# Projections of the last two groups moved into the periods of a causal attention, and maxima scores of four heads joined in one product

## The chip, the cores and the metric

One Trainium2 chip, one program on its 8 cores (two dies of four). The metric is the device time of one execution in microseconds (us), which is that of the slowest core. Time before: 267.79 us, the median of 3 runs (267.74 to 267.89).

## The reference, cut to what matters

Two layers, each an attention and a mixture of experts, both modulated (a gain, a shift and a gate from a conditioning vector). The change lies in the first layer's attention: causal, 16 heads of 8 features, 512 tokens for each of 4 batches.

```python
q = (x @ Wq).reshape(b, t, h, d) * scale
k = (x @ Wk).reshape(b, t, h, d) * scale
v = (x @ Wv).reshape(b, t, h, d)
dot = jnp.einsum('bqhd,bkhd->bhqk', q, k)
dot = jnp.where(causal[None, None], dot, -jnp.inf)
attn = jax.nn.softmax(dot, axis=-1)
out = jnp.einsum('bhqk,bkhd->bqhd', attn, v).reshape(b, t, h * d)
return out @ Wo
```

Two cores share a batch; in this attention each of them computes all 512 tokens.

## The kernel before

The stage is `add_causal_attention` (line 406). Its 16 heads go in 4 groups of 4, a head padded to 32 rows, so that a group fills the 128 partitions. For each group queries and keys are projected (one product of 512 columns in float32 each, `project_queries`, `project_keys`, lines 480 to 492), rounded by ScalarE and stacked by VectorE: a `scalar_tensor_tensor` puts the rounded part and the rest below each other (lines 714 to 726), so that one product keeps the precision. GpSimd (POOL) then copies the keys of each head into a buffer of its own that is zero elsewhere (`pad_keys`, line 798).

Each score is computed twice. First with queries on the partitions (`scores`, line 500): only the maximum of each row is taken from it (`maximum`, line 728, a reduction straight from PSUM, negated). A unit `s` is one tile of 128 queries for two heads, one bank each, with keys only up to the tile's end (but at least 256 columns), and a product in bfloat16 that adds the causal mask on the diagonal block. 8 units make a group; they alternate between banks 0, 1 and 2, 3, so unit `s` waits for the maximum of unit `s - 2`. PE turns the maxima (`turn_maxima`, line 522, four transposes into bank 7), VectorE adds them into the queries as one more feature (`add_maxima`, line 739). Then the scores come with keys on the partitions (`key_scores`, line 532), already less their maximum. ScalarE takes the exponential (`exp`, line 665), and `values` (line 550) multiplies with the values, which carry a column of ones for the sums. A unit `u` of key scores is one head and one kind of key tiles: kind 0 is tile 0 (512 columns), kind 1 tiles 1 and 3 (384 and 128), kind 2 tile 2 (256). 12 units make a group, alternating between banks 4 and 5; unit `u` waits for the exponential of unit `u - 2`. `sums` (line 562) turns the results back, `normalise` divides.

The order of the work is written out by hand for each engine, which runs its list in order. After a prologue (`before`) come periods `p` = 0 to 4 (`body`). Period `p` has the key scores of group `p`, between them the maxima scores of group `p + 1` and the values and sums of group `p - 1`. The last group (period 3) has an order of its own (`last_scores`, line 596), with four banks for the key scores. The prologue projects groups 0 and 1, computes the maxima scores of group 0 and between them projects groups 2 and 3 as well. ScalarE copies these four results from banks 6 and 7 into SBUF (lines 683 to 687), where `wqk[1]` and `const_own`, loaded only later, lend their space; rounding and stacking for groups 2 and 3 happen in periods 0 and 1 from there. Where PE has nothing to do, `keep_clock` (line 64) issues products on zeros. The modulation's last products (line 117) and VectorE's work on them (lines 102 to 111) use bank 7 in period 0.

POOL's list has, beside `pad_keys`, background work: it rounds weights for later stages and takes the rest, in pieces of 512 columns, five pieces ahead of each of `pad_keys(2)` and `pad_keys(3)`. Their raw loads come from SP's queue, each waiting until the buffer is free. `load_all` (line 1912) loads `wqk[1]` and `const_own` in the stage of the mixture of experts.

Of the kernel before, what the change touches and what calls it, by code (L numbers as in the profile page):

```python
# [22 lines left out]
P = 128  # L23
# [12 lines left out]
HG = 4  # L36
# [369 lines left out]
def add_causal_attention(nc, ps, xT, xP, hT, vall, wqk, wv, output, gate, k, keys, selection, raw_split, start, background):  # L406
# [9 lines left out]
    with ExitStack() as ctx:  # L416
# [5 lines left out]
        key_bank = lambda g: ps[:, (6, 5, 6, 6)[g], :]  # L422
        query_source = lambda g: query_bank(g) if g < 2 else start["kept"][2 * g - 4]
        key_source = lambda g: key_bank(g) if g < 2 else start["kept"][2 * g - 3]
        kept = sem("kept")
# [5 lines left out]
        NST = 3 * HG  # L431
        PIECES = 5
# [19 lines left out]
        NS = 2 * NB  # L452
        score_banks = lambda s: (0, 1) if s % 2 == 0 else (2, 3)
        LAST = (NG - 1) * NST
        exp_bank = lambda n: ps[:, 4 + n % 2, :] if n < LAST else ps[:, (4, 5, 0, 3)[(n - LAST) % 4], :]

        def bank_of(u):

            pair, n = divmod(u, 6)
            return 2 * pair + n % 2, n // 2  # L460
# [6 lines left out]
        block = ctx.enter_context(nc.Block())  # L467

# [10 lines left out]
        def _(pe):  # L479
            def project_queries(g):  # L480
                if g == 2:
                    pe.wait_ge(q_stacked, 1)
                elif g == 3:
                    pe.wait_ge(kept, 1)
                pe.matmul(query_bank(g), wqk[:, 0, g, :], hT[:], start=True, stop=True).then_inc(query_done, 1)

            def project_keys(g):
                if g == 2:
                    pe.wait_ge(k_stacked, 1)
                elif g == 3:  # L490
                    pe.wait_ge(kept, 2)
                pe.matmul(key_bank(g), wqk[:, 1, g, :], hT[:], start=True, stop=True).then_inc(key_done, 1)

            def project_values():
                pe.wait_ge(kept, 4)
# [4 lines left out]
            def scores(g, s):  # L500
                pair, i = divmod(s, NB)
# [6 lines left out]
                wait_past(pe, max_ready, g * NS + s - 1)  # L508
                w = max(i + 1, 2) * P
                tile = slice(i * P, (i + 1) * P)  # L510
                for n, bank in enumerate(score_banks(s)):
                    h = 2 * pair + n
                    if g == 0:
                        r = slice(h * QW, (h + 1) * QW)
                        pe.matmul(ps[:, bank, 0:w], qst[0][r, tile], kst[0][r, 0:w], start=True, stop=False, skip_group_check=True)
                    else:
                        pe.matmul(ps[:, bank, 0:w], qst[g % 2][:, tile], keys[g * HG + h][:, 0:w], start=True, stop=False, skip_group_check=True)
                for bank in score_banks(s):
                    mm = pe.matmul(ps[:, bank, tile], k["ident_bf"], k["causal_bf"], start=False, stop=True, skip_group_check=True)  # L519
                mm.then_inc(scores_ready, 1)  # L520

            def turn_maxima(g):
                pe.wait_ge(max_ready, NS * (g + 1))
                if g == 0:
                    pe.wait_ge(kept, 3)
                elif g == 1:
                    pe.wait_ge(start["modulation"].ready, 1)
# [4 lines left out]
            def key_scores(g, u):  # L532
# [5 lines left out]
                if g < NG - 1 or u < 2:  # L538
                    wait_past(pe, exp_ready, g * NST + u - 1)
                elif u >= 4:  # L540
                    pe.wait_ge(exp_ready, LAST + u - 3)
                h, kind = bank_of(u)
                bank = exp_bank(g * NST + u)
                for j, c in PARTS[kind]:
                    pe.matmul(bank[:, c:c + T - j * P], keys[g * HG + h][:, j * P:(j + 1) * P], qmax[:, j * P:T], start=(c == 0), stop=False, skip_group_check=True)
                for _, c in PARTS[kind]:
# [3 lines left out]
            def values(g, j):  # L550
# [3 lines left out]
                pe.wait_ge(exp_ready, NST * g + HALF + 2 * (kind_of[j] + 1))  # L554
# [22 lines left out]
            def before():  # L577
# [7 lines left out]
                for s in range(NS):  # L585
                    scores(0, s)
                    if s in (1, 4):
                        project_queries(2 + s // 4)
                    elif s in (2, 5):
                        project_keys(2 + s // 4)  # L590
                    elif s != 3:
# [1579 lines left out]
```

## Time and profile before

| | |
|---|---|
| time of the runs, median (range) | 267.79 us (267.74 to 267.89) |
| time of the profiled execution | 268.48 us |
| span of its slowest core (2); all cores | 266.7 us; 264.3 to 266.7 us |
| busy on core 2: PE, VectorE, ScalarE, POOL | 94%, 68%, 55%, 50% |
| the causal attention on core 2 | from 9.9 to about 80 us |
| ScalarE's exponentials there | 48, mean 529 ns |
| VectorE's maxima there | 32, mean 821 ns |

A trace has one line for each instruction or for several alike in a row: start (us from the span's start), duration (us), engine, line of the kernel, operation, what it writes and reads, how many; in brackets how long the engine stood idle before it and what ended that. PE is TensorE's matmuls, PEld its weight loads, DVE is VectorE, ACT ScalarE, POOL GpSimd, SP the queue that issues DMAs. A matmul in float32 is recorded as two passes, and a busy PE is not PE at its peak, since matmuls overlap; the distance between the starts of weight loads tells better what a product takes.

### The profile page before, as it was taken

What the parts mean: (1) busy time and instruction counts of PE and PEld (TensorE: products, weight loads), DVE (VectorE), ACT (ScalarE), POOL (GpSimd) and SP (SyncE); (2) the same over time, 40 slices, a digit from 0 to 9 for tenths busy, and PEclk for the clock granted to TensorE, in tenths of its full rate; (3) what the DMA queues carried; (4) which work ended last, traced back from release to release, by engine and by line L of the source; (5) the groups of instructions that cost most, each with busy time, mean ns of one, the idle gap of its engine ahead of it and who ended that gap; (6) DMA issues with size and microseconds to landing.
All of it is one profiled execution on the core that took longest, in us unless ns stands there. A gap on an engine that the chain in (4) does not pass through costs nothing. (4 is left out here: it accounts for less than half of the span.)

```text
span 266.7 us, 4869 instructions; the slowest of 8 cores (264.3 to 266.7 us)
## 1 busy us (share of the span) xinstructions
PE 250.0 (94%) x1683; PEld 188.6 (71%) x1683; DVE 180.9 (68%) x424; ACT 146.7 (55%) x275; POOL 132.9 (50%) x193
## 2 busy tenths in 40 slices
PE   8998879798999999999889999999999998899995
PEld 6545656566566678778556777789989884599994
DVE  2467885737716799999796686778858572582563
ACT  4533736345574655365525757746656566578900
POOL 9538998988701299930171387368857400100000
PEclk9999999799999999999999999999999999999999
DMA  5850323122000553000015300000000000000000
GB/s 111 270 122 0 98 68 123 71 81 79 12 0 0 151 196 130 20 4 0 0 40 180 158 0 1 2 0 2 0 5 0 2 0 2 0 0 2 1 0 20
DMA packets 6455, 13.02 MB, mean 49 GB/s; under 512 B 1696, under 2 KB 4000, under 8 KB 6304
## 3 DMA queue, kind: packets, MB, share of 16 engines
q1 hardware_dynamic: 6432, 12.72, 15.7%
q8 instruction: 13, 0.21, 0.3%
q14 instruction: 10, 0.08, 0.1%
HBM read 12.59 MB, written 0.13 MB: 48 GB/s over the span
## 5 line engine op out<-in xcount | busy, mean ns | idle before, releaser
L671 ACT ACTIVATE cau_pT<-ps 128x512 f32<-128x512 f32 (+1 forms) x48 | 24.1, 529 | 26.3 <-PE ps L547 26.3
L1250 DVE CUSTOM_DVE_ANT_0 ps<-ps,rel_diag 128x512 f32<-128x512 f32 x32 | 22.3, 700 | 15.4 <-PE ps L973 14.0
L736 DVE TENSOR_REDUCE cau_negmax<-ps 128x2 f32<-128x256 f32 (+3 forms) x32 | 25.6, 821 | 8.6 <-PE ps L519 8.4
L1154 ACT ACTIVATE rel_probs<-ps,rel_negmax 128x512 f32<-128x512 f32 x32 | 21.9, 689 | 11.7 <-DVE rel_negmax L1250 11.1
L1159 ACT COPY rel_pT<-ps 128x512 f32<-128x512 f32 x31 | 18.1, 583 | 11.8 <-PE ps L1054 11.8
L67 PE MATMUL ps<-idle 128*128 128x256 bf16 x146 | 21.9, 291 | 2.6 <-DVE ln_modulated L368 1.2
L1951 POOL TENSOR_TENSOR up_lo<-raw,up_hi 128x512 fp32r<-128x512 f32 (+1 forms) x18 | 23.6, 1310 | 1.4
L1545 PE MATMUL ps<-h_hi,up_hi 128*128 128x512 f32 (+1 forms) x68 | 24.1, 354 | 0.0
L1546 PE MATMUL ps<-h_lo,up_hi 128*128 128x512 f32 (+1 forms) x68 | 23.1, 340 | 0.0
L1547 PE MATMUL ps<-h_hi,up_lo 128*128 128x512 f32 (+1 forms) x68 | 23.1, 340 | 0.0
L67 PEld LDWEIGHTS ps<-idle 128*128 128x128 bf16 x146 | 14.9, 107 | 7.4 <-issue 2.0
L1054 PE MATMUL ps<-const,rel_probs 128*128 128x128 f32 x128 | 19.2, 274 | 0.1
L1621 ACT CAST m_hid_hi<-m_hidden 128x512 fp32r<-128x512 f32 x17 | 10.6, 622 | 15.1 <-DVE m_hidden L1665 13.9
L1019 PE MATMUL ps<-pe,rel_g 128*128 128x132 f32 x128 | 17.2, 276 | 0.0
L1723 PE MATMUL ps<-m_hidden,down 128*128 128x256 f32 x64 | 16.7, 383 | 0.0
L1791 DVE TENSOR_TENSOR m_hidden<-ps,m_acts 128x512 f32<-128x512 f32 x16 | 11.0, 691 | 7.6 <-PE ps L1742 6.3
L1054 PEld LDWEIGHTS ps<-const,rel_probs 128*128 128x128 f32 x128 | 14.6, 141 | 2.1 <-issue 0.6
L1645 DVE TENSOR_TENSOR m_hid_lo<-m_hidden,m_hid_hi 128x512 fp32r<-128x512 f32 x17 | 14.9, 877 | 1.3
L1019 PEld LDWEIGHTS ps<-pe,rel_g 128*128 128x128 f32 x128 | 15.6, 190 | 0.1
L1545 PEld LDWEIGHTS ps<-h_hi,up_hi 128*128 128x128 f32 x68 | 12.8, 189 | 2.2 <-ACT m_acts L1633 0.3
L1405 POOL MEMSET r_stack<- 128x512 f32 (+1 forms) x2 | 0.8, 418 | 27.1 <-POOLq L194 27.1
L1547 PEld LDWEIGHTS ps<-h_hi,up_lo 128*128 128x128 f32 x68 | 12.8, 188 | 1.6
(323 smaller groups left out, 677.3 us busy)
## 6 DMA issues: line engine op xcount, KB each, us to landing
raw<-in_up SPq DMA_DIRECT2D x8, 512.0 KB, 3.9
down<-in_down SPq DMA_DIRECT2D x1, 2176.0 KB, 10.5
raw<-in_down SPq DMA_DIRECT2D x2, 512.0 KB, 3.4
const_own<-in_own SPq DMA_DIRECT2D x1, 522.0 KB, 9.4
raw<-in_pe SPq DMA_DIRECT2D x1, 512.0 KB, 3.1
raw<-in_wp SPq DMA_DIRECT2D x1, 512.0 KB, 3.4
wqk<-in_wqk SPq DMA_DIRECT2D x1, 512.0 KB, 7.8
wqk<-in_wqk SPq DMA_DIRECT2D x1, 384.0 KB, 4.9
```

The costliest lines, as they stand in the source:

```text
L67: pe.matmul(bank[:, 0:TQ], k["idle"][:, 0:P], k["idle"], start=True, stop=True, skip_group_check=True)
L671: act.activation(pT[:, (g * HG + h) % NPT, kind * T:kind * T + w], exp_bank(n)[:, 0:w], ACT.Exp, scale=SCALE).then_inc(exp_ready, 1)
L736: ve.tensor_reduce(negmax[:, i, col:col + QW + 1:QW], ps[:, first:first + 2, 0:(i + 1) * P], AX_X, ALU.max, negate=True).then_inc(max_read ...
L1019: mm = pe.matmul(DIAG[:, i, m * REG:(m + 1) * REG], g32[n % 3][:, lo:lo + P], pe_32[:, m, keys], start=True, stop=True, skip_group_check=True)
L1054: tr = pe.transpose(bank[:, jj * TQ + i * P:jj * TQ + (i + 1) * P], probs[:, n % 2, i, j * P:(j + 1) * P], k["ident"])
L1154: act.activation(probs[:, n % 2, i, :], S(i), ACT.Exp, bias=negmax[:, n, i:i + 1], scale=-1.0).then_inc(exp_ready, 1)
L1159: act.copy(pT[:, n % NPT, 2 * half:2 * half + 2, :].rearrange("p j q -> p (j q)"), TURN).then_inc(copied, 1)
L1250: ve.tensor_tensor_reduce(S(i), S(i), diag_of(n, i), -1.0, -NEG, ALU.add, ALU.min, negmax[:, n, i:i + 1]).then_inc(max_ready, 1)
L1545: pe.matmul(out, w_hi, h_hi, start=True, stop=False, skip_group_check=True)
L1546: pe.matmul(out, w_hi, h_lo, start=False, stop=False, skip_group_check=True)
L1547: return pe.matmul(out, w_lo, h_hi, start=False, stop=True, skip_group_check=True)
L1951: pool.tensor_tensor(parts[n][1][:, to], src, rounded.bitcast(F32), ALU.subtract).then_inc(raw_split, 1)
```

## The change

- The projections of groups 2 and 3 leave the prologue: keys of group `p + 2` behind unit 3 of period `p` (0 and 1), queries behind unit 5, all into bank 7. The keys wait until the turned maxima have been read from that bank and the modulation is done, the queries until the keys are stacked. ScalarE's four copies and the borrowed space go; rounding and stacking read PSUM, two units later than before. In the prologue `keep_clock` stands behind each of the 8 score units.
- For groups 1 to 3 a unit of maxima scores takes all four heads where the tile is 0 (one product of four times 128 columns into one bank) or 1 (two products of twice 256 columns into two banks): 6 units for 8. The mask is one product for each bank, its operand repeated by the access pattern, and the maximum is one reduction for four heads. The padded keys lie as before, reached through a view that steps over heads.
- Two key score units of kind 2 become one of two heads, with one exponential of 512 columns: 10 units for 12. The places of the other work in the lists follow the new numbers; in the last period the banks come in the order 0, 3, 4, 5, and `spread_gates` and `sums` stand behind units 4 and 5, where 5 and 6 were.
- `wqk[1]` and `const_own` are loaded in this stage, behind the small loads, and no more in the mixture of experts.

```diff
-        query_source = lambda g: query_bank(g) if g < 2 else start["kept"][2 * g - 4]
-        key_source = lambda g: key_bank(g) if g < 2 else start["kept"][2 * g - 3]
-        kept = sem("kept")
...
-        NST = 3 * HG
-        PIECES = 5
+        NST = 5 * HG // 2
+        PIECES = (5, 5)
...
-        NS = 2 * NB
+        FIRST_UNITS = tuple((i, pair) for pair in (0, 2) for i in range(NB))
+        units_of = lambda g: FIRST_UNITS if g == 0 else ((0, 0), (1, 0), (2, 0), (2, 2), (3, 0), (3, 2))
+        heads_of = lambda g, i: HG if g > 0 and i < 2 else 2
+        units_before = lambda g: sum(len(units_of(n)) for n in range(g))
         score_banks = lambda s: (0, 1) if s % 2 == 0 else (2, 3)
         LAST = (NG - 1) * NST
-        exp_bank = lambda n: ps[:, 4 + n % 2, :] if n < LAST else ps[:, (4, 5, 0, 3)[(n - LAST) % 4], :]
+        exp_bank = lambda n: ps[:, 4 + n % 2, :] if n < LAST else ps[:, (0, 3, 4, 5)[(n - LAST) % 4], :]
...
-            return 2 * pair + n % 2, n // 2
+            pair, n = divmod(u, 5)
+            return (2 * pair + n % 2, n // 2) if n < 4 else (2 * pair, 2)
...
-                if g == 2:
-                    pe.wait_ge(q_stacked, 1)
-                elif g == 3:
-                    pe.wait_ge(kept, 1)
+                if g >= 2:
+                    pe.wait_ge(k_stacked, g + 1)
                 pe.matmul(query_bank(g), wqk[:, 0, g, :], hT[:], start=True, stop=True).then_inc(query_done, 1)
 
             def project_keys(g):
-                if g == 2:
-                    pe.wait_ge(k_stacked, 1)
-                elif g == 3:
-                    pe.wait_ge(kept, 2)
+                if g >= 2:
+                    pe.wait_ge(qmax_ready, g - 1)
+                    pe.wait_ge(q_stacked, g)
+                    pe.wait_ge(start["modulation"].ready, 1)
                 pe.matmul(key_bank(g), wqk[:, 1, g, :], hT[:], start=True, stop=True).then_inc(key_done, 1)
...
-                pe.wait_ge(kept, 4)
+                pe.wait_ge(k_stacked, 1)
...
-                pair, i = divmod(s, NB)
+                i, first = units_of(g)[s]
...
+                tile, banks = slice(i * P, (i + 1) * P), score_banks(s)[:1 if g > 0 and i == 0 else 2]
+                w = max(i + 1, 2) * P if g == 0 else (i + 1) * P
+                per_bank = heads_of(g, i) // len(banks)
+                for n, bank in enumerate(banks):
+                    h, out = first + n * per_bank, ps[:, bank, 0:per_bank * w]
                     if g == 0:
                         r = slice(h * QW, (h + 1) * QW)
-                        pe.matmul(ps[:, bank, 0:w], qst[0][r, tile], kst[0][r, 0:w], start=True, stop=False, skip_group_check=True)
+                        pe.matmul(out, qst[0][r, tile], kst[0][r, 0:w], start=True, stop=False, skip_group_check=True)
                     else:
-                        pe.matmul(ps[:, bank, 0:w], qst[g % 2][:, tile], keys[g * HG + h][:, 0:w], start=True, stop=False, skip_group_check=True)
-                for bank in score_banks(s):
-                    mm = pe.matmul(ps[:, bank, tile], k["ident_bf"], k["causal_bf"], start=False, stop=True, skip_group_check=True)
+                        pe.matmul(out, qst[g % 2][:, tile], keys_of(g, h, per_bank, 0, w), start=True, stop=False, skip_group_check=True)
+                for bank in banks:
+                    diagonal = ps[:, bank, 0:per_bank * w].rearrange("p (h c) -> p h c", c=w)[:, :, tile]
+                    mm = pe.matmul(diagonal, k["ident_bf"], k["causal_bf"].unsqueeze(1).broadcast_to([P, per_bank, P]), start=False, stop=True, skip_group_check=True)
                 mm.then_inc(scores_ready, 1)
...
+                pe.wait_ge(max_ready, units_before(g + 1))
+                pe.wait_ge(q_stacked, min(g + 2, NG))
...
+                elif u >= 2:
+                    pe.wait_ge(exp_ready, LAST + max(u - 3, 0))
...
-                for j, c in PARTS[kind]:
-                    pe.matmul(bank[:, c:c + T - j * P], keys[g * HG + h][:, j * P:(j + 1) * P], qmax[:, j * P:T], start=(c == 0), stop=False, skip_group_check=True)
-                for _, c in PARTS[kind]:
+                pieces = [(h, j, c) for j, c in PARTS[kind]] if kind < 2 else [(h + m, 2, m * 2 * P) for m in range(2)]
+                for head, j, c in pieces:
+                    pe.matmul(bank[:, c:c + T - j * P], keys_of(g, head, 1, j * P, (j + 1) * P), qmax[:, j * P:T], start=(c == 0), stop=False, skip_group_check=True)
+                for _, _, c in pieces:
...
-                for s in range(NS):
+                for s in range(len(FIRST_UNITS)):
                     scores(0, s)
-                    if s in (1, 4):
-                        project_queries(2 + s // 4)
-                    elif s in (2, 5):
-                        project_keys(2 + s // 4)
-                    elif s != 3:
-                        if s > 3:
-                            pe.wait_ge(kept, 3)
-                        keep_clock(pe, k, ps[:, 7, :], 3)
+                    keep_clock(pe, k, ps[:, 7, :], 3)
...
+                    elif u == 4:
+                        spread_gates()
                     elif u == 5:
-                        spread_gates()
-                    elif u == 6:
                         sums(g - 1)
-                    elif u == 10:
+                    elif u == 8:
...
-                    if ahead and u in (2, 4, 5, 6, 7, 8):
-                        scores(p + 1, (2, 4, 5, 6, 7, 8).index(u) + 2)
+                    if ahead and u in (2, 4, 6, 7):
+                        scores(p + 1, (2, 4, 6, 7).index(u) + 2)
+                    if more and u == 3:
+                        project_keys(p + 2)
+                    if more and u == 5:
+                        project_queries(p + 2)
...
-                w = WIDTHS[kind]
-                act.activation(pT[:, (g * HG + h) % NPT, kind * T:kind * T + w], exp_bank(n)[:, 0:w], ACT.Exp, scale=SCALE).then_inc(exp_ready, 1)
+                slot = (g * HG + h) % NPT
+                if kind < 2:
+                    dst, src = pT[:, slot, kind * T:(kind + 1) * T], exp_bank(n)
+                else:
+                    dst, src = pT[:, slot:slot + 2, 2 * T:2 * T + 2 * P], exp_bank(n).rearrange("p (m c) -> p m c", m=2)
+                act.activation(dst, src, ACT.Exp, scale=SCALE).then_inc(exp_ready, 1)
...
-                    act.wait_ge(query_done, g + 1)
-                    act.copy(query_source(g), query_bank(g)).then_inc(kept, 1)
-                    act.wait_ge(key_done, g + 1)
-                    act.copy(key_source(g), key_bank(g)).then_inc(kept, 1)
...
+                bank, heads, w = score_banks(s)[0], heads_of(g, i), (i + 1) * P
+                src = ps[:, bank:bank + (1 if g > 0 and i == 0 else 2), 0:w if heads == 2 else (HG * P)]
+                if heads == HG:
+                    src = src.rearrange("p b (h c) -> p (b h) c", c=w)
+                col = h * QW + MAXROW
+                ve.tensor_reduce(negmax[:, i, col:col + (heads - 1) * QW + 1:QW], src, AX_X, ALU.max,
...
-                           (wv[1], "wv1")):
+                           (wv[1], "wv1"), (const_own, "own")):
...
+            sp.dma_start(wqk[1][:], a["wqk1"].rearrange("p (m g n) -> p m g n", m=2, g=NG)).then_inc(attn_loaded[1], 16)
...
-                sp.dma_start(wqk[1][:], a["wqk1"].rearrange("p (m g n) -> p m g n", m=2, g=NG)).then_inc(attn_loaded[1], 16)
-                sp.dma_start(const_own[:], a["own"]).then_inc(attn_loaded[1], 16)
```

## Rows read from the trace of the kernel before

**Rows 1.** Spans of the cores: span, mean granted TensorE clock.
```profile
core 2: 266.7 us, clock 0.994
...
core 4: 265.7 us, clock 1.000
```

**Rows 2.** Busy us of PE, PEld, DVE, ACT, POOL by stretch, core 2; then granted clock.
```profile
48.00:49.00 1.00, 0.01 (x1) 0.01 (x1) 1.00 (x3) 0.54 (x1) 0.94 (x2) 1.00 0.18 66
49.50:53.00 3.50, 3.50 (x17) 2.53 (x16) 2.15 (x3) 0.99 (x2) 3.23 (x5) 0.51 0.00 0
```

**Rows 3.** Timeline of PE on core 2: start, duration; the turns and the closing filler.
```profile
23.87 0.66 PE L529 MATMUL ps<-const,cau_negmax 128*128 128x128 f32 x4 [0.99 <-DVE cau_negmax L736]
...
53.55 0.61 PE L529 MATMUL ps<-const,cau_negmax 128*128 128x128 f32 x4
...
66.50 0.61 PE L529 MATMUL ps<-const,cau_negmax 128*128 128x128 f32 x4
...
77.89 0.61 PE L67 MATMUL ps<-idle 128*128 128x256 bf16 x4
```

**Rows 4.** Timeline of core 4, PE and POOL, in the same stage.
```profile
24.46 0.66 PE L529 MATMUL ps<-const,cau_negmax 128*128 128x128 f32 x4 [0.99 <-DVE cau_negmax L736]
...
50.18 2.61 POOL L802 CAST up_lo<-cau_kst 32x512 fp32r<-32x512 f32 x4
...
52.89 0.47 PE L517 MATMUL ps<-up_lo,cau_qst 128*128 128x256 f32 x2 [1.16 <-issue]
...
76.88 0.61 PE L67 MATMUL ps<-idle 128*128 128x256 bf16 x4
```

**Rows 5.** Timeline of VectorE on core 2: maxima of the prologue, one of period 2.
```profile
16.57 0.96 DVE L736 TENSOR_REDUCE cau_negmax<-ps 128x2 f32<-128x768 f32 x1 [0.81 <-PE ps L519]
...
21.62 2.20 DVE L736 TENSOR_REDUCE cau_negmax<-ps 128x2 f32<-128x768 f32 x2 [0.67 <-PE ps L519]
...
59.35 0.96 DVE L736 TENSOR_REDUCE cau_negmax<-ps 128x2 f32<-128x768 f32 x1 [3.54 <-PE ps L519]
```

**Rows 6.** Timeline of PE on core 2: two projections of the prologue in a row.
```profile
11.76 1.02 PE L485 MATMUL ps<-h,wqk 128*128 128x512 f32 x2
12.62 1.02 PE L492 MATMUL ps<-h,wqk 128*128 128x512 f32 x2
```

**Rows 7.** Timeline of the weight loads on core 2 in period 2.
```profile
53.89 0.30 PEld L517 LDWEIGHTS ps<-up_lo,cau_qst 128*128 128x128 f32 x2
...
54.30 0.30 PEld L517 LDWEIGHTS ps<-up_lo,cau_qst 128*128 128x128 f32 x2
...
58.16 0.30 PEld L545 LDWEIGHTS ps<-cau_qmax,up_lo 128*128 128x128 f32 x2 [0.41 <-ACT cau_pT L671]
...
59.10 0.30 PEld L545 LDWEIGHTS ps<-cau_qmax,up_lo 128*128 128x128 f32 x2
...
59.52 0.19 PEld L545 LDWEIGHTS ps<-cau_qmax,up_lo 128*128 128x128 f32 x1
...
60.33 0.30 PEld L517 LDWEIGHTS ps<-up_lo,cau_qst 128*128 128x128 f32 x2
...
60.99 0.19 PEld L545 LDWEIGHTS ps<-cau_qmax,up_lo 128*128 128x128 f32 x1
```

**Rows 8.** Line 717 (ns min/median/max) and one sum of VectorE, core 2.
```profile
L717 DVE SCALAR_TENSOR_TENSOR cau_qst<-cau_qhi,const,ps x2: 739/744/749, 11.8 to 17.4; 128x512 fp32r<-128x512 f32 x2
L717 DVE SCALAR_TENSOR_TENSOR cau_qst<-cau_qhi,const,wqk x1: 1843/1843/1843, 32.4 to 32.4; 128x512 fp32r<-128x512 f32 x1
...
24.57 0.69 DVE L743 TENSOR_TENSOR cau_qmax<-cau_qst,ps 128x512 fp32r<-128x512 f32 x1 [0.75 <-PE ps L529]
```

**Rows 9.** Timeline of core 2: the modulation in period 0.
```profile
26.34 0.98 PEld L117 LDWEIGHTS ps<-mod_silu,wmod 128*128 128x128 f32 x8
...
29.30 0.16 DVE L111 SCALAR_TENSOR_TENSOR mod<-mod_sign,mod_size 128x2 f32<-128x2 f32 x1
```

**Rows 10.** Timeline of ScalarE on core 2 in the last period.
```profile
72.48 0.58 ACT L676 COPY cau_o<-ps 128x512 f32<-128x512 f32 x1
```

## What the change should do to the time

> **What bounds the kernel now.** I read the spans of the cores first, then PE's turns of the maxima, which open each period of the causal attention, then the rows between two of them. Core 2 is the slowest with 266.7 us, core 4 comes next with 265.7 [rows 1]. The run of this profile took 268.48 us, so 1.78 us lie around the span; the median of the three runs, 267.79, is 0.69 less. The reason to expect that is in the clock: on core 2 PE did nothing from 48.0 to 49.0 us, and from 49.5 to 53.0 the granted clock was 0.51, the lower level of 1.2 GHz [rows 2]. Half of 3.5 us is 1.7 us; without it core 2 would stand near core 4, whose span and 1.78 make 267.5, close to the median. I therefore reckon with core 4 and look at core 2 as well.
>
> On core 2 the stage's prologue ends with the first turn at 23.87, periods 0 and 1 take 29.68 together, period 2 12.95, and the last one, up to the filler products behind its values, 11.39 [rows 3]. Core 4 has the same points at 24.46 and 76.88, and there PE stood 1.16 us before the scores of group 3, until POOL's padded keys, begun at 50.18 and 2.61 long, were there [rows 4]. So three things end a period in turn: PE's list, VectorE's maxima, POOL's keys. The stages behind are fed by this one and are not edited; their length carries over.
>
> **The prologue.** It ends with VectorE's eight maxima. Of these the third waited 0.81 us and the seventh 0.67 for PE [rows 5], because a projection stands between the scores on PE: two passes, started 0.86 us behind the one before, busy 1.02 [rows 6]. Four such projections go and three filler products take their place. Both gaps together, 1.48, bound the gain from above, one of them alone, 0.67, from below; the fillers keep some 0.2 of the first, so I take 1.3. ScalarE's four copies go too and hid behind these maxima: nothing. The first turn comes at 22.6 (core 4: 23.2). The second key stack comes 0.6 earlier with it, and so does POOL's whole list.
>
> **Costs on PE,** as distances between weight loads [rows 7]: a pair of scores 256 columns wide 0.41, one 384 wide with a key product of the second kind 0.94, that key product alone 0.42 (so 0.52 for the scores), a pair 512 wide 0.66, and 0.81 for a key product of the third kind, a short wait and the four transposes of the sums. From 384 to 512 two times 128 columns cost 0.14, some 0.06 for 128. A key product of the first kind has one mask fewer than the second: 0.36. The new first unit is one product of 512 columns and a mask of 512: 0.36 and three times 0.06, 0.54; the second is two wide products, each with 128 columns of mask more: 0.66 and 0.12, 0.78. The nearest rows bound them, 0.41 to 0.66 for the first, 0.66 to 0.9 for the second. Together 1.32 for the 1.64 of four narrow pairs; but the two stand ahead of the values where two narrow ones stood, 0.50 more there and 0.82 less later. The joined third kind is, like the second, two products of 512 columns together and two masks: 0.42 (0.35 to 0.66), and with the transposes again 0.81. A projection is 0.90, between 0.86 and 1.02 [rows 6], since the weights of what follows load meanwhile.
>
> The Trainium skill, "TensorE: Matmul & The Clock Gate", section "Back-to-back issue gap", gives an isolated matmul N/2.4 + 2.5 ns, by which I estimate the two units at 0.43 and 0.65. The 384-wide pair would be 0.44 by it where the trace has 0.52, so the trace is 0.08 dearer; by the page the three periods together would be 0.7 shorter and the sum 265.4.
>
> **Costs on VectorE.** One maximum over 768 elements takes 0.96 and the one over 1024 that follows ends the pair after 2.20, so 1.24 [rows 5]. It starts 0.25 behind the end of its product on PE: 59.35 [rows 5] against 59.10 [rows 7]. The stacking takes 0.74 from PSUM, 1.84 in period 0 from the kept copy in SBUF; a sum with one PSUM operand took 0.69 [rows 8], and POOL was at work beside that one. The projections now stay in PSUM, so I take 0.74; 1.84 is the other end.
>
> **Period 0.** The first weights of the modulation came 2.47 after the turn, now 2.97 with the dearer units. Its VectorE part ended at 29.46, 3.12 behind [rows 9]; the new key projection waits for it: 6.1. PE has the modulation, busy 0.98 [rows 9], three key products and scores until then, up to 5.7, and waits. Projection to 7.0. Then ScalarE rounds (0.58, a copy of 512 columns [rows 10], and 0.1 for the bias), VectorE stacks in 0.74, with 0.4 for hand-overs: 8.8. Behind the waiting query projection PE holds all its later key products, and so ScalarE its exponentials and VectorE its last two maxima; ahead of it PE has only 0.42 + 0.52 + 0.36, up to 8.3. Projection to 9.7, key product 0.36, scores 0.66: 10.7. From here VectorE ends the period: 0.25, maximum 1.24, query stack 0.74, last maximum 1.24, less 0.1 of overlap: 14.1.
>
> **Period 1.** From the turn to the third key product PE took 53.55 to 58.16 in period 2, 4.61 [rows 3, 7], and 5.11 now. Then 0.42 + 0.52 + 0.42, projection 0.90, joined pair and transposes 0.81, scores 0.52, key product 0.36: 9.1; the stacked keys are there at about 9.2. Projection 0.90, key product 0.36, scores 0.66: 11.1, and the same tail of 3.4: 14.5. Periods 0 and 1 make 28.6 against 29.68 on core 2.
>
> **Period 2** has no projection: 5.11 + 0.42 + 0.52 + 0.42 + 0.81 + 0.52 + 0.36 + 0.36 + 0.66 = 9.2, then 0.25 and two maxima in 2.4: 11.9 against 12.95. POOL's keys just stop binding: on core 4 they ended at 52.79 and come at least 0.6 earlier, at 52.2, when the turn at 51.8 has passed too.
>
> **The last period.** The sums of group 2 stand one product earlier, behind a copy of 0.58 [rows 10] that follows an exponential now twice as wide. PE waits up to 0.75, nothing at least; I take 0.6 less 0.15 for the merged products: 11.85 against 11.39.
>
> **Moved loads.** Two DMAs on SP's queue go from the mixture stage into this one. The next raw load behind them waits for POOL's splits, and the scores for none of them; in the later stage only raw loads follow. Nothing, if they land; a late raw load would hold POOL, whose cover is 1 us.
>
> **Sum.** Core 2: 22.6 + 28.6 + 11.9 + 11.85 = 74.95 for 77.89. Core 4 with its start at 23.2: 75.55 for 76.88, 2.34 ahead of where core 2 was, so the slowest span is 266.7 - 2.34 = 264.4, and with 1.78 the time 266.1. That is 0.6% under the median of the runs; a measurement of this kernel can tell 0.2%, 0.54 us, from no change.
>
> **Rivals.** *Given back.* Units of 0.66 and 0.9 add 0.24 in each of three periods, four projections of 1.02 add 0.5, the sums' wait 0.3: 1.5 more, 267.6, no change. For it: the same projections return to the very engine that is busiest, beside a chain that goes twice through ScalarE and VectorE. Against it: the distances above are read with work on both sides.
>
> *The clock falls.* This is the way to slower. At the end of period 0 PE has three key products and a pair of scores left, 1.9, is through 12.6 after the turn and waits until 14.1, and as long in period 1: 1.5 us each, on every core, where 1.0 us without work went ahead of the fall on core 2 [rows 2]. One fall costs 1.7: 267.8, no change. It decides when both fall on the same core: 269.5. Against it: the first turn has waited 0.99 [rows 4] at the full clock, and the new gaps stand in denser lists. The Trainium skill's "TensorE: Matmul & The Clock Gate", section "Part 1: The HAM clock gate", has activity release the throttle in a free-running watch, so that the same gap may or may not cost; one core of eight in the trace agrees.
>
> *VectorE still waits for POOL.* If the two stacks of a period kept 1.84 at worst, it would grow by up to 2.2, and 268.3, the point of slower, is reached with 2.2 in both periods together; I price it at 1.3 each, 268.7. Against it are the 0.69 and 0.74 [rows 8].
>
> *Not what it says.* Joining four heads might save nothing, as VectorE pays by the element; 256 elements more cost 0.28, so 0.12 of a maximum is fixed, and two fewer save 0.24 per group. That lies within the forecast's bounds.
>
> **Numbers.** Forecast 0.64 (265.0 to 267.2 its own range, all faster), given back 0.16, clock 0.07 with one fall and 0.06 with two, stacking 0.07. Faster 0.64, same 0.23, slower 0.13. The range begins at 264.8 (units at 0.42 and 0.66, 0.6 less; no wait for the sums, 0.45; a shorter modulation) and ends at 268.0, past the given-back case and one fall.
>
> **What would show it.** Right: first turn near 22.6, periods near 14.1, 14.5 and 11.9, stacks of 0.74, a PE gap of 1.5 ahead of the second and third turn ended by VectorE, one near 0.7 ahead of the sums. Wrong: a granted clock of half behind those gaps, PE waiting longer than 0.5 for the stacked keys, or periods 0 and 1 above 30 together.

## The result, and the profile after

The changed kernel took 266.02 us (median of 4 runs, 265.82 to 266.14), the kernel before 267.84 beside it: ratio 0.9928, 95% interval 0.9911 to 0.9945. The forecast was 266.1 and faster. Medians and ratios here are of fast executions alone, without those in which one die ran longer at a lower clock.

The spans of the cores, to be held against [rows 1]:

```profile
core 0: 264.2 us, clock 1.000
...
core 2: 263.3 us, clock 1.000
...
core 4: 263.4 us, clock 1.000
```

Core 0 is the slowest and core 2 the fastest of the eight, all at the full clock. Before, core 2 stood at 266.7 [rows 1], in an execution 0.64 above the median of 267.84, and the fastest, core 0, at 264.3. So from the slowest to the slowest 2.5 us went, from the fastest to the fastest 1.0: a good part of the gain is a spread that has gone.

PE's turns of the maxima and the first filler product behind the last values, timeline of core 2 after (start, duration, engine and line; the bracket is the idle time before it and who ended it), to be held against [rows 3]:

```profile
22.49 0.66 PE L531 MATMUL ps<-const,cau_negmax 128*128 128x128 f32 x4 [0.99 <-DVE cau_negmax L738]
...
36.72 0.66 PE L531 MATMUL ps<-const,cau_negmax 128*128 128x128 f32 x4 [1.21 <-DVE cau_negmax L738]
...
51.01 0.66 PE L531 MATMUL ps<-const,cau_negmax 128*128 128x128 f32 x4 [1.20 <-DVE cau_negmax L738]
...
62.78 0.66 PE L531 MATMUL ps<-const,cau_negmax 128*128 128x128 f32 x4 [0.55 <-DVE cau_negmax L738]
...
69.84 0.66 PE L568 MATMUL ps<-const,cau_o 128*128 128x128 f32 x4 [0.38 <-ACT cau_o L680]
...
74.56 0.61 PE L67 MATMUL ps<-idle 128*128 128x256 bf16 x4
```

The periods are 14.23, 14.29, 11.77 and 11.78, the same on every core to 0.03. VectorE's last maximum ends the wait ahead of each turn. What is left of the spread, 0.9 us, is there before the first turn: the cores begin the stage at different times. Core 0, the slowest, after:

```profile
10.70 1.10 PE L488 MATMUL ps<-h,wqk 128*128 128x512 f32 x2 [0.30 <-PEq L194]
...
23.34 0.66 PE L531 MATMUL ps<-const,cau_negmax 128*128 128x128 f32 x4 [0.99 <-DVE cau_negmax L738]
```

Core 2 begins at 9.86 and has its turn at 22.49; from the first projection to the turn both take 12.6.

Period 0 of core 2 after, the lines of the new chain on PE, VectorE and POOL:

```profile
22.90 0.48 PE L521 MATMUL ps<-up_hi,cau_qst 128*128 128x512 f32 x1
...
23.26 0.82 PE L521 MATMUL ps<-up_hi,cau_qst 128*128 128x512 f32 x2
...
24.15 1.06 PE L500 MATMUL ps<-wv,h 128*128 128x128 f32 x8
...
26.59 0.59 DVE L105 TENSOR_SCALAR mod_sign<-mod 128x2 f32<-128x2 f32 x1
...
27.34 1.19 DVE L109 SCALAR_TENSOR_TENSOR mod_size<-mod_size,mod 128x2 f32<-128x2 f32 x1
...
28.87 1.10 PE L495 MATMUL ps<-h,wqk 128*128 128x512 f32 x2 [0.72 <-DVE mod L111]
...
30.73 0.75 DVE L724 SCALAR_TENSOR_TENSOR cau_kst<-cau_khi,const,ps 128x512 fp32r<-128x512 f32 x1 [1.14 <-ACT cau_khi L663]
...
31.53 1.12 PE L488 MATMUL ps<-h,wqk 128*128 128x512 f32 x2 [0.31 <-DVE cau_kst L724]
...
34.79 0.74 DVE L716 SCALAR_TENSOR_TENSOR cau_qst<-cau_qhi,const,ps 128x512 fp32r<-128x512 f32 x1
```

```profile
26.55 0.61 POOL L1940 CAST up_hi<-raw 128x512 fp32r<-128x512 f32 x1
27.24 1.27 POOL L1949 TENSOR_TENSOR up_lo<-raw,up_hi 128x512 fp32r<-128x512 f32 x1
```

The first joined unit takes 0.36 (22.90 to 23.26), the second 0.89 (to 24.15). The key projection waits 0.72 for the modulation, two of whose small VectorE operations end with the POOL operations beside them (26.55 + 0.61 = 27.16, 27.24 + 1.27 = 28.51). The stacks are at 0.74 and 0.75 [rows 8].

### The profile page after: what moved, and what is told of

Same layout as the page of the kernel before. It is cut to its first block and busy times, and to the rows that moved or that the text cites. A ratio compares the mean times of both kernels' runs of the same rounds, so it can differ in the third digit from the quotient of the medians.

```text
span 264.2 us, 4817 instructions; the slowest of 8 cores (263.3 to 264.2 us)
## 1 busy us (share of the span) xinstructions
PE 247.6 (94%) x1668; PEld 186.1 (70%) x1668; DVE 178.3 (67%) x418; ACT 143.2 (54%) x263; POOL 131.6 (50%) x193
## 5 line engine op out<-in xcount | busy, mean ns | idle before, releaser
L675 ACT ACTIVATE cau_pT<-ps 128x512 f32<-128x512 f32 x40 | 22.8, 599 | 29.0 <-PE ps L550 28.9
L738 DVE TENSOR_REDUCE cau_negmax<-ps 128x2 f32<-128x768 f32 (+5 forms) x26 | 24.9, 975 | 10.1 <-PE ps L524 10.1
L67 PE MATMUL ps<-idle 128*128 128x256 bf16 x161 | 24.8, 294 | 2.6 <-DVE ln_modulated L368 1.2
L1949 POOL TENSOR_TENSOR up_lo<-raw,up_hi 128x512 fp32r<-128x512 f32 (+1 forms) x18 | 22.9, 1271 | 1.4
L1548 PE MATMUL ps<-h_lo,up_hi 128*128 128x512 f32 (+1 forms) x68 | 23.2, 341 | 0.0
L67 PEld LDWEIGHTS ps<-idle 128*128 128x128 bf16 x161 | 16.5, 108 | 7.6 <-issue 2.0
```

The costliest lines, as they stand in the source:

```text
L67: pe.matmul(bank[:, 0:TQ], k["idle"][:, 0:P], k["idle"], start=True, stop=True, skip_group_check=True)
L675: act.activation(dst, src, ACT.Exp, scale=SCALE).then_inc(exp_ready, 1)
L738: ve.tensor_reduce(negmax[:, i, col:col + (heads - 1) * QW + 1:QW], src, AX_X, ALU.max, negate=True).then_inc(max_ready, 1)
L1548: pe.matmul(out, w_hi, h_lo, start=False, stop=False, skip_group_check=True)
L1949: pool.tensor_tensor(parts[n][1][:, to], src, rounded.bitcast(F32), ALU.subtract).then_inc(raw_split, 1)
```

## The experiments

### Four corners: projections in the prologue or in the periods, two heads or four

The changed kernel with eight units of two heads; its joined key scores stay:

```
- units_of = ... FIRST_UNITS if g == 0 else ((0, 0), (1, 0), (2, 0), (2, 2), (3, 0), (3, 2))
- heads_of = lambda g, i: HG if g > 0 and i < 2 else 2
+ units_of = lambda g: FIRST_UNITS
+ heads_of = lambda g, i: 2
```

> The changed kernel with the maxima scores of groups 1 to 3 back in eight units of two heads (the projections stay in the periods, the joined key scores too). By the prediction's prices the joining saves 0.32 us of PE and 0.24 of VectorE in each of three periods: 0.3 to 0.4 us each, most of it in period 2, so 266.7 to 267.3 us. Rival, that joining four heads saves nothing, as VectorE pays by the element and PE by the column: 266.0 to 266.3. A loss of over 1.5 us would say that the joining did more than its own prices.

266.64 us (266.41 to 267.14), ratio to the kernel before 0.9955 (0.9938 to 0.9972). From the first turn to the fourth it took 40.64 (22.49 to 63.13 on core 7) for 40.29, so 0.35 on the path where 0.9 to 1.2 was expected in all. The time lies just under the 266.7 of the theory and over the 266.3 of the rival, and the interval overlaps that of the changed kernel, so the times do not settle whether the joining of the maxima saves anything at this place. The periods say more: on core 2 period 2 takes 12.96 for 11.77 and period 1 14.51 for 14.29, so the joining saves there, but period 0 is shorter with two heads, 13.16 for 14.23:

```profile
22.76 0.66 PE L531 MATMUL ps<-const,cau_negmax 128*128 128x128 f32 x4 [0.99 <-DVE cau_negmax L738]
...
26.86 0.57 DVE L109 SCALAR_TENSOR_TENSOR mod_size<-mod_size,mod 128x2 f32<-128x2 f32 x1
...
27.90 1.08 PE L495 MATMUL ps<-h,wqk 128*128 128x512 f32 x2
```

Here the modulation's operation meets the end of another POOL operation and takes 0.57 for 1.19; the key projection comes 5.14 behind the turn, for 6.38, and these 1.24 are more than the 1.07 by which period 0 is shorter.

Both joinings, with the projections back in the prologue and kept in SBUF:

```
+ query_source = lambda g: query_bank(g) if g < 2 else start["kept"][2 * g - 4]
...
+ if s in (1, 4): project_queries(2 + s // 4)
+ elif s in (2, 5): project_keys(2 + s // 4)
...
- if more and u == 3: project_keys(p + 2)
- if more and u == 5: project_queries(p + 2)
```

> The joined units and joined key scores of the changed kernel, but the projections of groups 2 and 3 in the prologue and kept in SBUF, as in the kernel before. Theory, that the first turn is late by the projections on PE: turn at 23.8 to 24.0 us for 22.5, stacks of 1.0 to 1.9 us where they meet POOL; periods 0 and 1 no longer than in the kernel before, period 2 about 11.8 unless POOL's keys bind. 266.9 to 267.6 us. Rival, that the joining alone makes the whole gain and the moved projections give back what the prologue saves: 266.0 us or under.

268.67 us, ratio 1.0018 (1.0003 to 1.0033): later than expected, and for a reason that was only half foreseen. Timeline of its core 0, and a line of its core 2:

```profile
24.48 0.66 PE L539 MATMUL ps<-const,cau_negmax 128*128 128x128 f32 x4 [0.99 <-DVE cau_negmax L754]
37.19 0.66 PE L539 MATMUL ps<-const,cau_negmax 128*128 128x128 f32 x4 [1.02 <-DVE cau_negmax L754]
49.21 2.62 POOL L820 CAST up_lo<-cau_kst 32x512 fp32r<-32x512 f32 x4
49.35 0.66 PE L539 MATMUL ps<-const,cau_negmax 128*128 128x128 f32 x4 [0.71 <-DVE cau_negmax L754]
51.93 0.77 PE L526 MATMUL ps<-up_lo,cau_qst 128*128 128x512 f32 x1 [1.92 <-issue]
66.17 0.66 PE L539 MATMUL ps<-const,cau_negmax 128*128 128x128 f32 x4 [0.54 <-DVE cau_negmax L754]
```

```profile
51.83 0.47 PE L526 MATMUL ps<-up_lo,cau_qst 128*128 128x512 f32 x1 [2.24 <-issue]
```

Periods 0 and 1 take 12.71 and 12.16, 3.7 us less than the changed kernel's. In period 2 the scores of group 3 wait 1.92 for POOL's padded keys, which ended at 51.83 (49.21 + 2.62), and the granted clock falls: it is 0.50, the lower level of 1.2 GHz, from 52 to 58, and the period takes 16.82. Five cores of eight lose the clock there. Core 5 waits 1.68 at the same place, keeps the clock, and has a span of 262.8; core 2 waits 2.24, longer than core 0, and keeps it too.

Four pieces of POOL's splitting instead of five ahead of each group's keys, in that kernel and then in the kernel before:

```
- PIECES = (5, 5)
+ PIECES = (4, 4)
```

> As joined_only, but POOL splits four pieces of the next layer's weights ahead of the padded keys of each group instead of five, so that those of group 3 come some 4 us earlier. Theory, that joined_only lost only by POOL's late keys and the clock that fell behind that wait: turn at 23.8 to 24.4, periods of 12.7, 12.1, 11.8 and 11.8, clock 1.0 on all cores, 263.3 to 264.3 us, 2 us under the changed kernel: the projections in the periods then cost more (3.7) than they save in the prologue (1.4). Rival, that the projections in PSUM are needed for the gain: 266 us or more.

264.12 us (263.88 to 264.16), ratio 0.9855 (0.9819 to 0.9891), clock 1.0 on all cores.

> The kernel before, with four pieces of POOL ahead of the padded keys of each group instead of five, and nothing else: the fourth corner beside the changed kernel, units_two_heads and joined_44. Theory, that the joining itself is the gain and POOL's keys only its obstacle: period 2 at 12.9 to 13.0 on all cores, the clock at 1.0 on all, 266.8 to 267.4 us, so that joined_44 (264.0) is some 3 us under it by the joining alone, and the projections in the periods take back 2. Rival, that the kernel before lost its time to POOL's keys and to the fall of the clock, and the joining adds little: 265.0 us or less.

266.02 us (265.81 to 266.21), ratio 0.9921 (0.9896 to 0.9947). That one number is worth as much as the whole change. It misses the theory by 0.8 us and the rival's 265.0 by 1.0, so each had a part: POOL's list cost the kernel before some 2 us, and the joining is worth as much again (264.12). What POOL cost differs from core to core. Core 2 lost the clock [rows 2]; on core 4 PE waited 1.16 for the keys [rows 4], and period 2 took 14.37 for the 12.96 of before_44; core 0, with neither, lost 0.80 in period 0, where its query stack with both tensors in SBUF took 1.84 for 1.06. Core 0 of the kernel before, then of before_44:

```profile
32.61 1.84 DVE L717 SCALAR_TENSOR_TENSOR cau_qst<-cau_qhi,const,wqk 128x512 fp32r<-128x512 f32 x1
```

```profile
32.93 1.06 DVE L717 SCALAR_TENSOR_TENSOR cau_qst<-cau_qhi,const,wqk 128x512 fp32r<-128x512 f32 x1
```

The turns of core 2, first of joined_44, then of before_44:

```profile
24.45 0.66 PE L539 MATMUL ps<-const,cau_negmax 128*128 128x128 f32 x4 [0.99 <-DVE cau_negmax L754]
...
37.38 0.66 PE L539 MATMUL ps<-const,cau_negmax 128*128 128x128 f32 x4 [1.26 <-DVE cau_negmax L754]
...
49.91 0.66 PE L539 MATMUL ps<-const,cau_negmax 128*128 128x128 f32 x4 [1.07 <-DVE cau_negmax L754]
...
61.69 0.66 PE L539 MATMUL ps<-const,cau_negmax 128*128 128x128 f32 x4 [0.55 <-DVE cau_negmax L754]
```

```profile
23.77 0.66 PE L529 MATMUL ps<-const,cau_negmax 128*128 128x128 f32 x4 [0.99 <-DVE cau_negmax L736]
37.07 0.61 PE L529 MATMUL ps<-const,cau_negmax 128*128 128x128 f32 x4
50.24 0.61 PE L529 MATMUL ps<-const,cau_negmax 128*128 128x128 f32 x4
63.20 0.61 PE L529 MATMUL ps<-const,cau_negmax 128*128 128x128 f32 x4
```

First to fourth turn is 39.43 with two heads and 37.24 with four: the two joinings, of maxima and of key scores, are worth 2.2 us where POOL leaves them room, 0.37, 0.64 and 1.18 in the three periods. With four heads the changed kernel needs 40.29, so its four projections cost 3.05 in the periods, for 1.3 in the prologue. The two kernels also differ in what the stacks read and in POOL's pieces, and the changed kernel was not run with four pieces; in it the keys of group 3 are padded at 49.38 on core 2 (46.76 + 2.62), ahead of the turn at 51.01, so PE does not wait for them with five either. That the 3.05 is the projections alone is argued, then, and not shown. Busy time by stretch (the columns are length, then busy time of PE, PEld, DVE, ACT and POOL with counts, PE's clock, DMA share and rate). Periods 0 and 1 of joined_44, then of the changed kernel, core 2:

```profile
24.45:37.38 12.93, 10.43 (x74) 7.68 (x74) 11.31 (x15) 7.10 (x13) 11.42 (x13) 1.00 0.28 81
37.38:49.91 12.53, 11.45 (x94) 7.04 (x95) 9.12 (x12) 7.14 (x13) 10.88 (x14) 1.00 0.22 65
```

```profile
22.49:36.72 14.23, 11.99 (x78) 8.29 (x79) 10.15 (x15) 7.20 (x13) 13.04 (x16) 1.00 0.26 74
36.72:51.01 14.29, 13.09 (x99) 7.72 (x99) 8.54 (x12) 7.20 (x13) 12.08 (x15) 1.00 0.30 95
```

PE has 1.56 and 1.64 more to do and the periods are 1.30 and 1.76 longer. That these are alike does not show that PE's work is what holds the periods: in late_queries (below) PE has the same work and the periods are shorter by 0.92 and 0.61.

### What the stack in SBUF costs

Two kernels with the same work, in which ScalarE also copies each projection; the stack waits for the copy and reads the bank in the first, the copy in the second. Both have the loads of loads_back (below).

```
+ act.copy(key_source(p + 2), key_bank(p + 2)).then_inc(kept, 1)
...
- in1=key_bank(g),
+ in1=key_source(g),
```

> The kernel of loads_back, with ScalarE also copying each of the four projections of groups 2 and 3 to SBUF behind its rounding, and VectorE's stack waiting for that copy too but still reading the projection from PSUM. It is the control of copies_sbuf. The stacks stay at 0.74 to 0.75 us and POOL's operations at 1.27 and 2.62. A copy is 0.58, and each stack comes that much later: periods 0 and 1 grow by 0.5 to 1.2 each, 267 to 268.4 us.

267.06 us (266.68 to 267.43), ratio 0.9975 (0.9961 to 0.9989); periods 0 and 1 grew by some 0.55 each and every stack stayed at 0.73 to 0.75.

> As copies_psum, but the four stacks read the copies in SBUF, as the kernel before did. Theory, that a VectorE operation with both tensors in SBUF is slow beside POOL, and POOL beside it: those stacks that fall beside a POOL operation take 1.1 to 1.9 us for 0.74, POOL's operation beside them 1.6 or more for 1.27 (or 2.9 for 2.62), and the time is 0.4 to 3 us over copies_psum. Rival, that the stacks of the kernel before were long by their place alone (their wait counted in): 0.75 again and the time of copies_psum.

267.81 us, ratio 1.0008 (0.9997 to 1.0019), 0.75 over its control. Two stacks of its core 0 and the POOL operations beside them:

```profile
31.73 0.75 DVE L731 SCALAR_TENSOR_TENSOR cau_kst<-cau_khi,const,wqk 128x512 fp32r<-128x512 f32 x1 [1.69 <-ACT wqk L705]
...
46.85 1.82 DVE L731 SCALAR_TENSOR_TENSOR cau_kst<-cau_khi,const,const_own 128x512 fp32r<-128x512 f32 x1 [1.63 <-PE ps L527]
```

```profile
31.82 1.78 POOL L1960 TENSOR_TENSOR up_lo<-raw,up_hi 128x512 fp32r<-128x512 f32 x1
...
46.85 1.26 POOL L1960 TENSOR_TENSOR pe_lo<-raw,pe_hi 128x512 fp32r<-128x512 f32 x1
```

At 31.73 VectorE is first and keeps its 0.75 while POOL takes 1.78 for 1.27; at 46.85 POOL keeps 1.26 and VectorE takes 1.82. One of the two waits for the other. The Trainium skill, "SBUF — State Buffer", section "Who interferes with whom", has a VectorE instruction with two SBUF inputs contend in this way with a GpSimd one that reads SBUF, and one with at most one SBUF input, outside VectorE's two-port modes, not; the pair agrees.

### Whether PE's wait ahead of the turn lets the clock fall

```
+ if 0 < g < 3 and s == 5:
+     ve.tensor_reduce(again[:], src, AX_X, ALU.max, negate=True)
```

> The changed kernel, in which VectorE takes the last maximum of groups 1 and 2 twice, so that PE stands 1.23 us longer ahead of turns 1 and 2, some 2.4 for 1.2. If the clock holds: two times 1.23, so 268.3 to 268.6 us, clock 1.0 on all cores. If a gap of that length lets the clock fall, as the prediction's rival had it from 1.0 us on core 2 of the kernel before: a stretch of 3.5 us at 0.5 behind turn 1 or 2, 1.7 more for each, 270 to 272 us.

271.03 us (270.98 to 271.13), ratio 1.013 (1.0111 to 1.0148): the rival's side. PE waits 2.33 ahead of turns 1 and 2, and the granted clock falls behind turn 1 on five cores of eight, behind turn 2 on all. The turn and the stretch behind it on core 0, and the same stretch of core 4 (columns as above):

```profile
38.02 0.66 PE L532 MATMUL ps<-const,cau_negmax 128*128 128x128 f32 x4 [2.33 <-DVE cau_negmax L741]
```

```profile
38.00:39.00 1.00, 0.98 (x7) 0.83 (x7) 0.28 (x1) 0.00 (x0) 0.92 (x2) 0.92 0.31 55
39.00:42.00 3.00, 3.00 (x13) 0.94 (x16) 2.28 (x3) 0.00 (x0) 2.72 (x4) 0.50 0.22 77
```

```profile
38.00:39.00 1.00, 0.40 (x4) 0.40 (x5) 0.54 (x1) 0.00 (x0) 0.79 (x3) 1.00 0.00 0
39.00:42.00 3.00, 3.00 (x26) 1.11 (x24) 2.42 (x3) 0.00 (x0) 2.86 (x3) 1.00 0.36 96
```

PE gets 13 products done in the three microseconds at half clock for 26. Period 1 is 17.01 on core 0 and 15.42 on core 4: a fall costs 1.6 here. It can cost more: core 0 of joined_only, at 0.50 from 52 to 58, took 16.82 where 11.78 and its wait of 1.92 make 13.70. Waits of 1.2 in the changed kernel lost the clock on none of 16 occasions, those of 1.5 in copies_sbuf on none either. The Trainium skill, "TensorE: Matmul & The Clock Gate", section "Part 1: The HAM clock gate", has a free-running watch; that the same 2.33 falls on core 0 and not on core 4 agrees.

### The chain inside a period, and the smaller terms

The query projections in bank 6, in period 0 behind unit 2 and in period 1 behind the sums, stacked behind the last maximum:

```
- query_bank = ... (7, 4, 7, 7)
+ query_bank = ... (7, 4, 6, 6)
- if more and s == 4: stack_queries(p + 2)
+ if more and s == 5: stack_queries(p + 2)
```

> The changed kernel with the query projections in bank 6 instead of 7, which frees them of the key stack: in period 0 behind unit 2 (in the wait for the modulation), in period 1 behind the sums, and VectorE stacks them behind the last maximum, beside PE's turn. Theory, that the chain key projection, rounding, stack, query projection, stack, last maximum sets periods 0 and 1: the gap of 1.2 ahead of turns 1 and 2 becomes 0.5, period 0 goes from 14.2 to 12.3 to 13.0, period 1 from 14.3 to 13 or to where POOL's padded keys of group 3 end (about 50.7 us): 264.2 to 265.0 us. Rival, that PE's own list sets these periods: 265.7 to 266.1.

264.88 us (264.76 to 265.02), ratio 0.9885 (0.9868 to 0.9902). The waits ahead of turns 1 and 2 are 0.54 and 0.48, the periods 13.3 and 13.7, over the 12.3 to 13.0 and the 13 expected. Periods 0 and 1 of core 2:

```profile
22.80:36.11 13.31, 11.97 (x78) 8.37 (x79) 9.57 (x15) 7.03 (x13) 12.20 (x15) 1.00 0.27 79
36.11:49.79 13.68, 13.20 (x98) 7.74 (x98) 8.80 (x13) 7.00 (x14) 11.16 (x14) 1.00 0.32 98
```

PE is as busy as in the changed kernel (11.99 and 13.09), so what went is waiting: the chain held 0.92 and 0.61 of these periods. With period 2 at 12.05 the turns are 39.04 apart, so of the 3.05 that the move costs against joined_44, 1.80 is left.

> As late_queries, and POOL splits four pieces instead of five ahead of the padded keys of group 3, so that they come 1.9 us or more earlier. Theory, that POOL binds the end of period 1 once the queries are late: 0.3 to 1.0 us under late_queries, and no wait of PE for padded keys. Rival, that POOL does not bind: the time of late_queries within 0.2 us. A later stage that waits for the piece put off would show as a longer stage behind the attention.

264.62 us, ratio 0.9878 (0.9858 to 0.9898): 0.26 less, between the theory and the rival. Period 1 is 13.7 in both, so POOL does not bind its end. But with five pieces it held the scores of group 3 behind the turn on four cores of eight, most on the slowest, core 5 of late_queries:

```profile
51.26 0.47 PE L523 MATMUL ps<-up_lo,cau_qst 128*128 128x512 f32 x1 [0.59 <-DVE cau_qst L718]
```

The stack named there was done at 50.61, POOL's padded keys at 51.16; period 2 took 12.61, and 12.05 with four pieces, where no core waits.

> The changed kernel, with the two moved loads (the second layer's projection weights and own constants) back in the mixture stage, where the kernel before had them. The prediction priced the move at nothing: 265.8 to 266.2 us, turns and periods as in the changed kernel (14.2, 14.3, 11.8, 11.8). Rival, that part of the gain is from the loads (the mixture stage lighter) or that they cost POOL's pieces something in the attention: a change of over 0.4 us against 266.0, either way.

266.0 us, ratio 0.994 (0.9927 to 0.9954): nothing, as priced.

On joined_44, the four projections of the prologue behind units 2, 3, 4 and 7:

```
- if s in (1, 4): project_queries(2 + s // 4)
- elif s in (2, 5): project_keys(2 + s // 4)
+ if s in (2, 4): project_queries(1 + s // 2)
+ elif s in (3, 7): project_keys((s + 5) // 4)
```

> As joined_44, and the four projections of the prologue stand behind the scores of units 2, 3, 4 and 7 instead of 1, 2, 4 and 5, where VectorE has maxima and stacks queued or PE waits for the last maximum anyway. Theory, that the 1.4 us of the prologue came from the place of the projections and not from their number: turn at 22.5 to 22.9, 262.2 to 263.2 us. Rival, that four projections of 0.9 us on PE cost the prologue 1.4 wherever they stand: 263.3 to 264.3.

264.0 us, ratio 0.9852 (0.9825 to 0.9878). The earliest turn came at 23.49 for 23.77: the rival. The fourth filled PE's wait ahead of the turn (0.41 for 0.99), but behind the other three the maxima still wait 0.22 to 0.36 for PE's scores.

> As joined_44_late, and the sums of group 2 in the last period stand behind key product 6 instead of 5, where the kernel before had them. Theory, that the joined key products put them ahead of their copy: 0.3 to 0.5 us under joined_44_late, no wait of PE for that copy. Rival, that a later product waits instead: the same time within 0.2 us.

263.67 us (263.39 to 263.89), ratio 0.984 (0.9813 to 0.9867): 0.33 less, as expected, with the last period at 11.48 for 11.78, and under both kernels of this case.

## Why the prediction was right, and where it was not

- **First turn.** 22.6 forecast on core 2, 22.49 measured. The 1.3 of the projections was real: from the first projection to the turn core 2 took 13.90 before (9.97 to 23.87) and 12.63 after. For core 4, with which the time was reckoned, 23.2 was forecast and 22.50 came, since it began the stage 0.7 earlier than in the trace before (9.86 for 10.57). That the slowest span of 264.4 fitted, with 264.2, is in part luck: core 0 began late this time (10.70) and took core 4's place.
- **Periods.** 14.1, 14.5, 11.9 and 11.85 forecast; 14.23, 14.29, 11.77 and 11.78 measured. Through the filler products 74.95 forecast on core 2, 74.56 measured; 75.55 on the slowest, 75.43 measured on core 0.
- **Units.** The first, 0.54, took 0.36, under its lower bound of 0.41; the second, 0.78, took 0.89. Two errors of opposite sign, which nearly cancel, to 0.07.
- **Modulation.** The wait of 0.4 was 0.72. The step took the VectorE part over at 3.12 [rows 9], and it took 3.43 (25.29 to 28.72), as it met POOL's operations otherwise: the small operation of line 105 took 0.59 for 0.28 before, that of line 109 1.19 in both. With two-head units they took 0.18 and 0.57, and the part 2.41.
- **Waits.** Ahead of the turn 1.5 forecast, 1.2 measured; for the stacked keys 0.5 forecast in period 0, 0.31 measured; for the sums 0.6 and 0.38. Stacks of 0.74 held; the rival with stacks in SBUF was priced at 1.3 for each of two periods and costs 0.75 in all (copies_sbuf).
- **Clock.** The rival did not come at 1.2, but its mechanism is there: behind 2.33 the clock fell on most cores, and a fall there cost 1.6 for the 1.7 priced.
- **Where the step failed.** The sum compared with core 2, and so set periods 0 and 1 at 28.6 against 29.68, a gain of 1.1. Core 2 was the core with the fallen clock; the other seven took 26.65 to 27.50 before (27.24 on core 0, 24.05 to 51.29) and 28.5 after, so the change made these periods some 1.3 longer. The case called *given back* was happening inside the forecast: against joined_44 the move costs 3.05 in the periods for 1.3 in the prologue, 0.92 and 0.61 of it by the chain through ScalarE and VectorE (late_queries). Two gains paid for it. One is POOL's list, some 2 us (before_44), where the prediction wrote of the keys only that they "just stop binding"; in the changed kernel, with five pieces, the keys come 1.6 ahead of turn 2 (49.38 for 51.01), where in joined_only they come 2.5 behind it (51.83 for 49.35). The other is the joining, 2.2 us from the first turn to the fourth where nothing else holds the periods: the 1.18 in period 2 is close to the 1.05 that the sum had (12.95 to 11.9), but the 1.0 in periods 0 and 1 was lost to sight in the total with the projections. The last period got 0.39 longer, as forecast (0.46); 0.30 of that is the place of the sums (joined_44_late_sums).

## What to carry to other kernels

When the slowest core differs from the others, split the forecast into what all cores gain and what only that core had lost; here one number in a background engine's list was worth the whole change. Work moved from a prologue into a period costs its busy time there and also the waits of the chain that it joins: the same four projections cost these periods 3.05 us, and 1.80 where the query projections did not wait for the key stack. And try each part of a joint change alone, with the other limits in both positions: with five pieces of POOL the joining alone gained nothing (268.67), with four it made the faster kernel (264.12).

## What the runs showed of the hardware

- A 128x2 operation of VectorE between SBUF tensors took 1.19 or 0.57, ending in both cases with POOL's operation beside it (27.34 + 1.19 against 27.24 + 1.27; 26.86 + 0.57 against one of 0.61 begun at 26.81): on a chain even the smallest such operation can cost a whole POOL operation of 1.27.
- How long PE waits does not alone decide whether the clock falls. In joined_only a wait of 2.24 kept it on core 2 and 1.68 on core 5, while 1.92 lost it on core 0; 2.33 in maximum_twice lost it on five of eight cores at one turn and on all at the next; the kernel before lost it once behind 1.0 [rows 2].
